# Adaptive-layernorm block: the shift of q, k and v as fp32 products in column quarters, and W_up's shift rows behind the second batch's PV

### What is the reference?

```python
# x (4, 512, 512); D = 128; E = 4 experts of rank R = 8
mod = (silu(c) @ wmod).reshape(4, 6, 1, 512)
sa, ca, ga, sb, cb, gb = (mod[:, i] for i in range(6))
ga = (2 * (ga >= 0) - 1) * maximum(abs(ga), 0.25)      # gb likewise
h = layernorm(x) * (1 + ca) + sa
q, k, v = split(h @ Wqkv + bqkv)                       # 128 columns each
x = x + ga * (softmax(q @ k.T / sqrt(128)) @ v @ Wo + bo)
h = layernorm(x) * (1 + cb) + sb
best = one_hot(argmax(h @ gate_w.T + expert_bias))
x = x + gb * (h @ W_up.T + sum_e(best_e * (h @ lora_A[e].T) @ lora_B[e].T))
```

### Which lines change?

The shift of q, k and v: the vector `sa` is no longer split. It is copied into a zeroed tile of 32 columns for each of the four slices of the contraction, and one fp32 product for each slice writes to a quarter (32 rows) of the bank, from the unsplit weights. The four quarters are summed after the transposes, which are now 128 columns wide. W_up's shift rows: the eight products of `ffn_shift` go behind PV of batch 1, with bank 6 in place of bank 2; their evacuation by ScalarE goes behind that of O, and VectorE's part behind the low part of O. The small product with the gate's weights stays where it was.

```diff
     psum_plan:
-        (2, "fb"), (7, "gzb"), (4, "gz", 0),
+        (7, "gzb"), (4, "gz", 0),
...
-        order += [(m[0], "O", b), (m[4], "zT", b - 1), (f[2], "F", b - 1, 2)]
+        order += [(m[0], "O", b)]
+        if b == 1:
+            order += [(m[3], "fb")]
+        order += [(m[4], "zT", b - 1), (f[2], "F", b - 1, 2)]
...
-        sa_split = sb("sa_split", [P, NK, 2, B], F32R)
+        sa_wide = sb("sa_wide", [P, NK, QUARTER])
...
-        bqkv_rows = sb("bqkv_rows", [2 * B, 3 * D])
-        qb_row = sb("qb_row", [2 * B, 3 * D])
+        bqkv_rows = sb("bqkv_rows", [P, 3 * D])
+        qb_row = sb("qb_row", [P, 3 * D])
...
     TensorE:
             def qkv_shift_rows():
                 dst = open_bank("qb_row")
-                pe.wait_ge(S["sa_split_ready"], 2)
-                pe.wait_ge(S["wqkv_hi_ready"], NK)
-                pe.wait_ge(S["wqkv_lo_ready"], NK)
-                for kt in range(NK):
-                    both = sa_split[:, kt].rearrange("p a b -> p (a b)")
-                    nc.tensor.matmul(dst[0:2 * B, 0:3 * D], both, wqkv_lo[:, kt, :], start=kt == 0, stop=False)
-                    mm = nc.tensor.matmul(dst[0:2 * B, 0:3 * D], both, wqkv_hi[:, kt, :], start=False, stop=kt == NK - 1)
+                pe.wait_ge(S["sa_ready"], 1)
+                for kt in range(NK):
+                    pe.wait_ge(wqkv_in[kt], 16)
+                    mm = nc.tensor.matmul(dst[kt * QUARTER:(kt + 1) * QUARTER, 0:3 * D], sa_wide[:, kt, :],
+                                          raw["wqkv"][:, kt, 0:3 * D], start=True, stop=True)
                 mm.then_inc(S["qb_row_psum"], 1)
...
                 for j in range(3):
-                    mm = nc.tensor.transpose(dst[:, j * 2 * B:(j + 1) * 2 * B], qb_row[:, j * D:(j + 1) * D],
-                                             ident[0:2 * B, 0:2 * B])
+                    mm = nc.tensor.transpose(dst[:, j * P:(j + 1) * P], qb_row[:, j * D:(j + 1) * D], ident[:])
...
     ffn_shift is cut in two behind its first loop:
                 mm.then_inc(S["fb_psum"], 1)
+
+            def gate_shift_columns():
+
+                pe.wait_ge(S["sb_split_ready"], 2)
                 dst = open_bank("gzb")
...
             v_transposes(1)
-            ffn_shift()
+            gate_shift_columns()
             gate_and_lora_a(0)
...
                 pv(b)
+                if b == 1:
+                    ffn_shift()
                 z_transposes(b - 1)
...
     ScalarE:
                 softmax(b, (3,))
                 if b == 1:
-                    act.wait_ge(S["fb_psum"], 1)
-                    nc.scalar.activation(fb_hi[ZROWS:P, :].bitcast(F32R), at("fb")[ZROWS:P, :], ACT.Copy).then_inc(S["fb_hi_ready"], 1)
                     gz_evacuate(0)
...
                 o_high(b)
+                if b == 1:
+                    act.wait_ge(S["fb_psum"], 1)
+                    nc.scalar.activation(fb_hi[ZROWS:P, :].bitcast(F32R), at("fb")[ZROWS:P, :], ACT.Copy).then_inc(S["fb_hi_ready"], 1)
                 zT_evacuate(b - 1)
...
     VectorE:
-            def split_sa():
+            def widen_sa():
                 total = section("sa").rearrange("p (k b) -> p k b", k=NK)
-                nc.vector.tensor_copy(sa_split[:, :, 0, :], total).then_inc(S["sa_split_ready"], 1)
-                dve.wait_ge(S["sa_split_ready"], 1)
-                nc.vector.tensor_tensor(sa_split[:, :, 1, :], total, sa_split[:, :, 0, :].bitcast(F32),
-                                        ALU.subtract).then_inc(S["sa_split_ready"], 1)
+                dve.wait_ge(S["sa_zero"], 1)
+                nc.vector.tensor_copy(sa_wide[:, :, 0:B], total).then_inc(S["sa_ready"], 1)
...
-                nc.vector.tensor_reduce(qb[:], at("qb_col")[:, 0:3 * 2 * B].rearrange("p (j a b) -> p j b a", j=3, a=2),
+                nc.vector.tensor_reduce(qb[:], at("qb_col")[:, 0:3 * P].rearrange("p (j q r) -> p j r q", j=3, r=QUARTER)[:, :, 0:B],
                                         AX_X, ALU.add).then_inc(S["qb_ready"], 1)
...
                 v_low(b)
                 if b == 1:
-                    ffn_shift_rows()
                     gate_shift()
...
                 o_low(b)
+                if b == 1:
+                    ffn_shift_rows()
                 if not last:
                     for t in range(NT):
                         residual(b, t)
```

### What did one profiled run look like?

The page is one execution under the profiler, slowest core; times in us unless marked ns, Lnnn a source line. Parts: engine busy times, 40 slices in busy tenths (PEclk is TensorE's granted clock), DMA queues, the critical chain, the costliest instruction groups (busy, mean ns, idle before and its releaser), DMA issues.

```text
span 192.2 us, 2846 instructions
## 1 busy us (share of the span) xinstructions
PE 177.0 (92%) x951; PEld 139.0 (72%) x951; DVE 137.6 (72%) x339; ACT 90.9 (47%) x172; POOL 79.5 (41%) x106
## 2 busy tenths in 40 slices
PE   6897999989998789986999999999999999988991
PEld 6874757866766658864888788878887887767770
DVE  1839748799989854796885478569566493986964
ACT  3355045954168976420746596113565622456110
POOL 3544200278154980005778940015696000332750
PEclk9999999999999999999999999999999999999999
DMA  5999996910033000022021500000232000001315
GB/s 173 381 385 386 382 269 108 398 64 5 0 79 141 3 2 0 0 76 95 0 109 55 164 3 0 0 0 3 109 122 42 3 0 3 0 0 55 144 42 196
DMA packets 12221, 19.21 MB, mean 100 GB/s; under 512 B 2812, under 2 KB 3328, under 8 KB 12208
## 3 DMA queue, kind: packets, MB, share of 16 engines
q1 hardware_dynamic: 12208, 19.05, 29.2%
HBM read 14.83 MB, written 4.21 MB: 99 GB/s over the span
## 4 chain that ended last, share of the span: by engine, by line
PE 45%; DVE 4%; issue 1%; ACT 1%; POOL 1%; DVEq 0%; POOLq 0%
PE bank L349 31%; PE bank L476 2%; PE bank L503 2%; PE bank L579 1%; DVE xs L1152 1%; DVE stats L1159 1%; PE bank L527 1%; PE bank L529 1%; PE bank L461 1%; PE bank L455 1%; PE bank L458 1%; PE bank L432 1%; PE bank L557 1%; DVE f_gb L1217 1%; ACT h2hi L844 1%
## 5 line engine op out<-in xcount | busy, mean ns | idle before, releaser
L1402 POOL TENSOR_TENSOR rstd<-var_eps,neg_half 128x1 f32<-128x1 f32 x16 | 8.8, 553 | 47.3 <-DVE var_eps L1163 47.3
L349 PE MATMUL bank<-wup_lo,h2hi 128*128 128x512 f32 x64 | 26.7, 417 | 0.6 <-DVE lbw L1085 0.6
L825 ACT ACTIVATE xn_p<-xs,shift,rstd 128x512 f32<-128x512 f32 x16 | 12.9, 815 | 27.7 <-POOL shift L1405 27.7
L349 PE MATMUL bank<-wup_hi,h2hi 128*128 128x512 f32 x64 | 25.3, 395 | 0.0
L349 PE MATMUL bank<-wup_hi,h2lo 128*128 128x512 f32 x64 | 25.2, 393 | 0.0
L1417 POOL TENSOR_TENSOR xs<-xs,f_gb 128x512 f32<-128x512 f32 x14 | 17.9, 1292 | 7.2 <-DVE f_gb L1217 7.2
L349 PE MATMUL bank<-h1lo,wqkv_hi 128*128 128x512 f32 x48 | 19.7, 411 | 1.2 <-ACT wqkv_hi L818 1.2
L1394 POOL TENSOR_TENSOR xs<-xs,gabo 128x512 f32<-128x512 f32 x16 | 20.3, 1302 | 0.1
L349 PE MATMUL bank<-h1hi,wqkv_hi 128*128 128x512 f32 x48 | 19.0, 395 | 0.0
L349 PE MATMUL bank<-h1hi,wqkv_lo 128*128 128x512 f32 x48 | 18.9, 394 | 0.0
L1379 POOL TENSOR_TENSOR wo_ga<-wo_raw,ga_bc 128x512 f32<-128x512 f32 x4 | 5.1, 1280 | 32.2 <-DMA ga_bc<-gates_dram 17.3
(11 more groups left out here) (180 smaller groups left out, 421.7 us busy)
## 6 DMA issues: line engine op xcount, KB each, us to landing
out_dram<-xs SPq DMA_DIRECT2D x16, 256.0 KB, 2.0
stage<-in_L_wmod_dram SPq DMA_DIRECT2D x3, 1024.0 KB, 6.8
xs<-in_L_wmod_dram SPq DMA_DIRECT2D x3, 1024.0 KB, 9.0
xs<-in_L_attn_x_dram SPq DMA_DIRECT2D x3, 1024.0 KB, 6.7
xs<-in_L_attn_x_dram SPq DMA_DIRECT2D x2, 512.0 KB, 3.9
f_gb<-in_L_ffn_W_up_dram SPq DMA_DIRECT2D x1, 1024.0 KB, 10.5
gb_bc<-gates_dram SPq DMA_DIRECT2D x4, 256.0 KB, 3.6
xn_p<-in_L_attn_Wqkv_dram SPq DMA_DIRECT2D x4, 192.0 KB, 7.9
```

Source lines behind the costliest of these rows:

```text
L349: mm = nc.tensor.matmul(dst, w, m, start=first and i == 0, stop=last and i == total - 1)
L825: nc.scalar.activation(xn2_p[:, t, :], xs[:, b, t, :], ACT.Identity, bias=shift[:, 1, t:t + 1], scale=rstd[:, 1, t:t + 1]).then_inc(S["xn2 ...
L1402: nc.gpsimd.tensor_tensor(rstd[:, 1, t:t + 1], var_eps[:, 1, t:t + 1], neg_half[:, 0:1], ALU.pow).then_inc(S["ln2_rstd"], 1)
```

### How long did it take before?

| what | value |
|---|---|
| median of 3 runs | 194.16 us (193.78 to 194.17) |
| the profiled execution | 194.07 us, span 192.2 us |
| TensorE matmul busy | 177.0 us, 92% |
| VectorE, ScalarE, GpSimd busy | 137.6 us, 90.9 us, 79.5 us |
| granted TensorE clock | 0.998 of full speed |
| the chain that ended last | TensorE alone from 89.02 to 162.12 us, then a stretch of VectorE, GpSimd and ScalarE to 173.79, TensorE again to 187.00, VectorE to the last store |

### Faster or slower?

Change in run time: -1.6%.

The changed kernel took 190.95 us (median of 4 runs, 190.63 to 191.06), the kernel before 194.08 us in the same job. The ratio is 0.9839 with a 95% interval of 0.9822 to 0.9856, so 3.1 us were gained (2.8 to 3.5 us). The profiled execution has a span of 189.1 us against 192.2 us; TensorE's matmul time fell from 177.0 to 176.1 us, and its granted clock is 0.997.

A forecast was written before the change was run, and what follows sets the result against it. TensorE was taken to set the pace, nearly without a break from 89 to 162 us. Gains of 0.5 and 2.4 us sum to 2.9 us, less some 0.1 us for new waits: 191.3 us, range 190.4 to 192.3 us.

The forecast's parts named there:

- The q, k, v shift: First part: four fp32 products in quarters take 0.75 us for eight products' 1.40 us; transposes give back 0.1 us; gain 0.5 us.
- strongest way to the other side: Quarters do not overlap (some 2.6 us for 1.4), VectorE's chain to O's low part stays: 195.3 us; chance of slower 0.03.
- The old place of W_up's shift: Second part, before the first W_up product: 1.9 us of products and a 0.55 us wait go; later stages start 2.5 us earlier.
- The new place: Second part, behind PV: 2.39 us of TensorE waiting takes in 1.9 us of products; VectorE makes low rows in idle time.
- the 0.1 us held back for new waits: Taken off the 2.9 us sum: some 0.1 us expected to be left in new waits here or there.

### Why was the prediction right?

**The main cause.** The kernel became 3.1 us faster (190.95 against 194.08 us), and the move of W_up's eight shift products gave most of it: with the move alone the kernel gained 2.6 us, with the q, k, v shift in quarters alone 0.45 us. The move took 1.9 us of TensorE's work, and a wait for VectorE behind it that cost 0.7 us, out of a stretch where TensorE set the pace. It put the work back where TensorE had been waiting for VectorE, and there it is nearly free: with seven of the eight products left out the kernel was no faster (191.07 us). The prediction said 191.3 us with 190.4 to 192.3 us.

**The q, k, v shift.** Predicted: four fp32 products side by side take 0.75 us where eight split ones took 1.40 us, and three wider transposes give back 0.1 us; gain 0.5 us. The size came out, but partly by luck, since two things that the sum left out nearly cancel. Measured were 0.78 us for the products. But the first of them starts 0.33 us after the ordinary product ahead of it (23.38 to 23.71), and the second ordinary product behind them 0.34 us after the first (24.49 to 24.83), where 0.23 us was the distance in both places before, which takes back 0.21 us. On the other side the transposes gave back next to nothing (0.27 us against 0.25 us), and TensorE reached them sooner: 0.27 us behind the product ahead of them (25.07 to 25.34) instead of 0.43 us (25.55 to 25.98). In both kernels they start 0.15 us after the end of VectorE's addition of the bias, which thus seems to set their time. That addition before:

```profile
25.28 0.55 DVE L1064 TENSOR_TENSOR qb_row<-bank,bqkv_rows 8x384 f32<-8x384 f32 x1 [1.02 <-PE bank L407]
```

And after:

```profile
24.63 0.56 DVE L1070 TENSOR_TENSOR qb_row<-bank,bqkv_rows 128x384 f32<-128x384 f32 x1 [0.65 <-PE bank L407]
```

The whole stretch went from 3.12 to 2.55 us, 0.57 us shorter, and 0.45 us (0.3 to 0.6) came out in the time. With the four products in one quarter, one after another, they held TensorE for 2.70 us and the kernel was 1.8 us slower than the changed one. That was one half of the prediction's strongest way to the other side, and the quarters are what prevents it; the other half, a chain of VectorE up to the low part of O that does not move, did not happen either (below). The Trainium skill, page "TensorEngine Tiling (Array Packing)", section "Theoretical Speedup", gives up to 4 times for a dimension of 32 or less; measured here are 2.70 / 0.78 = 3.5 times. Its section "Key Properties" says that a change of the tiling mode drains the engine. No run here shows this drain by itself: the 0.34 us behind the products compare with 0.32 us behind the three transposes of 128 columns (25.61 to 25.93), which use no quarters.

**The old place of W_up's shift.** Predicted: 1.9 us of products and a wait of 0.55 us behind them disappear, and the stages behind start 2.5 us earlier since TensorE releases VectorE and ScalarE there. Measured: the first W_up product started 3.17 us earlier, 0.63 us of which were already there at the scores of batch 1, from the q, k, v shift and the start of the execution, so 2.54 us. With the two shift products' banks exchanged, the order of VectorE's two evacuations with them, and everything else in place, only the wait went and the kernel gained 0.8 us (0.5 to 1.0); the remaining 1.8 us of the move's 2.6 us are by subtraction the products themselves, which held TensorE for 1.95 us there. The waits of VectorE on TensorE show the release: VectorE waits for TensorE before it copies the gate's rows, and the low part of O follows its start by 6.05 us in both kernels, so that it came forward by 3.18 us with it. Before:

```profile
81.87 0.68 DVE L1059 COPY gates<-bank 4x512 f32<-4x512 f32 x1 [1.43 <-PE bank L386]
...
87.92 0.68 DVE L1144 TENSOR_TENSOR o_lo<-bank,o_hi 128x512 fp32r<-128x512 f32 x1
```

After, with the shift's low rows (`lbw`) and the first residual behind:

```profile
78.69 0.68 DVE L1065 COPY gates<-bank 4x512 f32<-4x512 f32 x1 [0.99 <-PE bank L389]
...
84.74 0.68 DVE L1150 TENSOR_TENSOR o_lo<-bank,o_hi 128x512 fp32r<-128x512 f32 x1
85.45 0.76 DVE L1091 SCALAR_TENSOR_TENSOR lbw<-stage,low_rows,bank 32x512 fp32r<-32x512 f32 x1
86.86 0.75 DVE L1158 SCALAR_TENSOR_TENSOR xs<-bank,row_inv,xs 128x512 f32<-128x512 f32 x1 [0.66 <-issue]
```

**The new place.** Predicted: 1.9 us of products fit into 2.39 us of waiting, and VectorE makes the shift's low rows in idle time. Measured: with seven of the eight products left out behind PV (the product of probabilities and v) the kernel took 191.07 us, no less than with all of them, and the wait for the low part of O was 1.60 us in place of 0.71 us; with the eight made twice it took 1.0 us more, so that about 0.9 us of room was still left. The output projection is timed by VectorE's own chain there, not by TensorE. VectorE's low rows take 0.76 us from 85.45 us, and the first residual comes at 86.86 us behind 0.66 us of idle time, so they are hidden too.

**What was mis-sized.** The prediction's sum was 2.9 us less 0.1 us for new waits; 3.1 us were measured, with 2.8 to 3.5 us possible, so the time alone does not show an error. The traces show where the sum was too small. The waits were read from the idle time in brackets, which counts from the modelled end of the last matmul; what a removal gives back, or what can be filled, is the distance of two starts less the usual 0.23 us. The rows of the kernel before that stand ahead of the three waits:

```profile
70.85 0.39 PE L529 MATMUL bank<-h2lo,gzw 128*72 128x512 f32 x1
...
84.22 0.39 PE L349 MATMUL bank<-phi,v_hi 128*128 128x512 f32 x1
...
86.86 0.40 PE L349 MATMUL bank<-wup_hi,h2hi 128*128 128x512 f32 x1
```

The wait behind the old place, predicted at 0.55 us, was thus 71.79 - 70.85 - 0.23 = 0.71 us. With the 1.95 us of products, and less some 0.1 us by which the small products for the gate take longer after the change (66.43 to 66.73 us against 68.99 to 69.21 us), this makes the 2.54 us of the trace, where the prediction had 2.4 us. The q, k, v shift gave 0.57 us where it had 0.5 us, and the 0.1 us held back for new waits was not needed: from the first W_up product to the output projection are 17.23 us before and 17.21 us after. The same reading gives the room behind PV: 85.23 - 84.22 - 0.23 = 0.78 us and 89.02 - 86.86 - 0.23 = 1.93 us, together 2.71 us instead of 2.39 us. Less the 1.86 us of products this leaves 0.85 us, and 0.88 us are found in the changed kernel's trace. Both traces have the later start of the projection behind the low part of O (1.1 us from start to start, where it is 0.94 us in four traces of variants), so in other executions the room can be 0.15 us smaller.

**What stays open.** By the times alone the q, k, v shift is worth 0.3 to 0.6 us. The traces are finer up to the scores of batch 1: from the second group of modulation products to these scores pass 45.49 to 45.50 us in three traces with the split products and 44.89 to 44.94 us in four with the quarters, so 0.55 to 0.61 us. Whether a part of it is lost behind that, or the difference to 0.45 us is noise, is not settled. Nor is it shown what makes the starts around the fp32 products 0.1 us later.

### What carries over to other kernels?

On an engine that sets the pace, moving work is worth as much as removing it, if the target is a wait that another engine's chain times: measure the room there as the distance between two starts less the usual one (0.23 us here), and look whether the chain behind the wait has moved forward by as much as the removed work. Look too at what the moved work's buffer does: here the bank that it left to its successor had cost another 0.7 us. A few rows can be made as fp32 products in separate quarters of the columns: here four of them took 0.78 us where eight split products took 1.40 us, of which 0.21 us went back into later starts around them.

### What did the runs show that was not expected?

- Three transposes with 8 columns held TensorE for 0.25 us, three with 128 columns for 0.27 us. The number of columns hardly counted here.
- The making of batch 2's output weights hangs on a broadcast from DRAM, whose landing time varies between executions. From VectorE's start on the gate's rows to GpSimd's first use of the broadcast passed 6.8 us in the changed kernel's profile (78.69 to 85.52 us), and 8.4 us in that of the kernel with seven products left out (78.49 to 86.89 us). It was 6.7 to 6.8 us in five other traces, the kernel before among them, and 7.3 us in the one with one quarter. At 8.4 us it was late enough to be seen on TensorE, which waited for the normalised x2 where it otherwise does not:

```profile
97.41 0.40 PE L352 MATMUL bank<-h1hi,wqkv_hi 128*128 128x512 f32 x1
98.39 1.97 PE L503 MATMUL bank<-ident,xn_p 128*128 128x128 f32 x16 [0.58 <-ACT xn_p L830]
```

  The broadcast was used 1.6 us later there, and by the starts TensorE waited 98.39 - 97.41 - 0.23 = 0.75 us. So this path, over GpSimd's weights, ScalarE's normalisation of batch 3 and then of x2, is an estimated 0.8 us from being the limit. That execution's profile was 0.4 us longer than the changed kernel's although its output projection had started earlier. The chain of waits of that execution runs through the broadcast, which landed 5.3 us after its issue. That the late landing is the cause was read from this one profile and not tried by itself.
